# Two chosen experts per token in place of all sixteen, and a scan whose input product VectorE makes alone

## The edit

All 64 products of dt·x with B are made by DVE from PSUM; ACT's copies and POOL's products go. PE adds up the states of all four groups. The expert slots no longer run beside the scan.

Weights and tokens are no longer split. After the routing of a half, matmuls with a triangular matrix and with ones give each token its place in each of its two experts. POOL writes every token's row (128 floats) twice to a table in DRAM, with indirect DMAs of 128 rows, at places grouped by expert. A list of 31 tiles (the most that can be needed) is worked out on one partition, PE and SP load it into registers, and each tile of 128 rows of one expert is fetched, turned, projected, multiplied, turned back, projected down and stored to its place. When all tiles are stored POOL fetches the two rows of every token with 16 indirect DMAs, and PE multiplies them by diagonal matrices of the two weights, which also turns them back to channels on partitions.

```diff
-        def on_dve(k):
-            return k < LEAD_END and k % 2 == 1
...
+ROOM = BATCH * T
+TILES = (TOP_K * ROOM - E) // P + E
+ROWS = E * ROOM + 32 * P
+XIN, XGT, HID, HIDT, YOUT = 4, 3, 4, 3, 4
+STATE_SUM = (7, 6, 7, 6)
...
 @block.sync
-            for c in range(CHUNKS_W):
...
+            sp.dma_start(W[:, :, 0:F], gate_w.rearrange("e h f -> h e f")).then_inc(S["wg_in"], 16)
+            sp.dma_start(W[:, :, F:2 * F], up_w.rearrange("e h f -> h e f")).then_inc(S["wu_in"], 16)
...
+            sp.dma_start(filled, empty.rearrange("p (n c) -> p n c", n=1).broadcast_to(filled.shape)).then_inc(S["empty_d"], 16)
+            sp.wait_ge(S["tab_r"], 2)
+            at = [sp.value_load(first_row[0:1, i:i + 1], min_val=0, max_val=ROWS - P) for i in range(TILES)]
+            sp.wait_ge(S["put_d"], 16 * TOP_K * BLOCKS)
+            def fetch(i):
+                if i >= XIN:
+                    sp.wait_ge(S["xt_r"], i - XIN + 1)
+                sp.dma_start(xin[:, i % XIN, :], xg[bass.ds(at[i], P), :]).then_inc(S[f"xin_d{i % XIN}"], 16)
+            def store(i):
+                sp.wait_ge(S["yo_r"], i + 1)
+                sp.dma_start(xg[bass.ds(at[i], P), :], yout[:, i % YOUT, :]).then_inc(S[f"yout_d{i % YOUT}"], 16)
+            for i in range(TILES + XIN + 4):
+                if i < TILES:
+                    fetch(i)
+                if i >= XIN + 4:
+                    store(i - XIN - 4)
 @block.gpsimd
-            def scan_input(k):
...
+            def put_tokens(hb):
...
+                for b in range(BLK):
+                    for j in range(TOP_K):
+                        g.indirect_dma_start(xg, bass.IndirectOffsetOnAxis(slot[:, hb, j, b:b + 1], 0),
+                                             rows[:, hb, b, :], None).then_inc(S["put_d"], 16)
...
+            for i in range(YOUT):
+                pool.wait_ge(S[f"yout_d{i}"], 16 * len(range(i, TILES, YOUT)))
+            for hb in range(HALVES):
+                for b in range(BLK):
+                    for j in range(TOP_K):
+                        g.indirect_dma_start(got[:, BLK * hb + b, j, :], None, xg,
+                                             bass.IndirectOffsetOnAxis(slot[:, hb, j, b:b + 1], 0))\
+                            .then_inc(S[f"got_d{BLK * hb + b}"], 16)
 @block.scalar
-            def copy_b(k):
...
+            for i in range(ITEMS):
+                back(1, i)
+            a.preload_act_table_set("silu_and_others")
+            def gate(i):
+                act.wait_ge(S["gu_r"], i + 1)
...
+                a.activation(gated[:, i % 2], bank[GU[i % 3]][:, 0:F], ACT.Silu, bias=zero).then_inc(S["si_r"], 1)
 @block.vector
-            for c in range(ACT_ROUNDS, ACT_ROUNDS + 4):
-                round_weights(c)
...
+            for k in range(SCAN0, STEPS):
                 scan(k)
                 if k:
                     weigh(k - 1)
-                if on_dve(k + 2):
+                if k + 2 < STEPS:
                     input_on_dve(k + 2)
...
+            weigh(STEPS - 1)
+            for i in range(ITEMS):
+                back(1, i)
+            list_tiles()
...
+                v.tensor_copy(xgT[:, i % XGT, :], bank[TX][:, 0:P]).then_inc(S["xg_r"], 1)
...
+                v.tensor_tensor(hid[:, i % HID], gated[:, i % 2], bank[GU[i % 3]][:, F:2 * F], ALU.mult)\
...
+                v.tensor_copy(hidT[:, i % HIDT], bank[TURN[i % 2]][:, 0:F]).then_inc(S["hidt_r"], 1)
 @block.tensor
+            def turn_tokens(i):
+                pe.wait_ge(S[f"xin_d{i % XIN}"], 16 * (i // XIN + 1))
...
+                t.transpose(bank[TX][:, 0:P], xin[:, i % XIN, :], ident[:]).then_inc(S["xt_r"], 1)
+            def project(i):
...
+                mm(bank[GU[i % 3]][:], xgT[:, i % XGT, :], W[:].rearrange("p e f -> p (e f)")[:, bass.ds(of[i] * 2 * F, 2 * F)],
+                   "gu_r")
+            def turn_hidden(i):
...
+            def down(i):
...
+            turn_tokens(0)
+            for i in range(TILES + 3):
+                if i + 1 < TILES:
+                    turn_tokens(i + 1)
+                if i < TILES:
+                    project(i)
+                if i >= 2 and i - 2 < TILES:
+                    turn_hidden(i - 2)
+                if i >= 3:
+                    down(i - 3)
```

More of the change, by code:

```diff
@@ L140, in build @@
[L140 to L148, removed]
+        load = sb("load", [P, HALVES, E])
+        slot_f = sb("slot_f", [P, TOP_K, BLK])
+        slot = sb("slot", [P, HALVES, TOP_K, BLK], U32)
@@ new lines, in build @@
+        rows = sb("rows", [P, HALVES, BLK, C])
+        diag = sb("diag", [P, BLOCKS, TOP_K, P])
+        cnt = sb("cnt", [1, 2, E], I32)
+        ntile = sb("ntile", [1, E])
+        cum = sb("cum", [1, E])
+        past = sb("past", [1, SLOTS, E])
+        past_n = sb("past_n", [1, SLOTS, E])
+        tile_e = sb("tile_e", [1, SLOTS])
+        tile_0 = sb("tile_0", [1, SLOTS])
+        expert = sb("expert", [1, SLOTS], I32)
+        first_row = sb("first_row", [1, SLOTS], I32)
+        xin = sb("xin", [P, XIN, C])
@@ L150, in build @@
+        xgT = sb("xgT", [P, XGT, P])
+        gated = sb("gated", [P, 2, F])
+        hid = sb("hid", [P, HID, F])
+        hidT = sb("hidT", [P, HIDT, F])
+        yout = sb("yout", [P, YOUT, C])
+        got = sb("got", [P, BLOCKS, TOP_K, C])
+        ring = sb("ring", [P, 3 + 3 + 3 + 3, N])
+        dtx = sb("dtx", [P, GROUPS, N])
+        BC = sb("BC", [P, GROUPS, N], F32R)
+        u, h, hc, dA = (ring[:, 3 * i:3 * i + 3] for i in range(4))
         var_in_w = xc[:, 0, 0:P]
         unit = xc[:, 1, 0:32]
-        L = [chk[:, hb, 0:BLK * E].rearrange("p (b e) -> p b e", e=E) for hb in range(HALVES)]
@@ L154, in build, with part @@
-        oh = [chk[:, hb, BLK * E:3 * BLK * E].rearrange("p (j b e) -> p j b e", j=2, e=E) for hb in range(HALVES)]
+        def part(hb, a, n):
+            return chk[:, hb, a * BLK * E:(a + n) * BLK * E]
+        L = [part(hb, 0, 1).rearrange("p (b e) -> p b e", e=E) for hb in range(HALVES)]
+        oh = [part(hb, 1, 2).rearrange("p (j b e) -> p j b e", j=2, e=E) for hb in range(HALVES)]
+        chosen = [part(hb, 3, 1).rearrange("p (b e) -> p b e", e=E) for hb in range(HALVES)]
+        place = [part(hb, 4, 1).rearrange("p (b e) -> p b e", e=E) for hb in range(HALVES)]
@@ L155, in build @@
+        own = [part(hb, 5, 2).rearrange("p (j b e) -> p j b e", j=2, e=E) for hb in range(HALVES)]
         tn = xm
@@ L188, in build @@
-        S = {n: ctx.enter_context(nc.semaphore(n)) for n in names}
[L191 to L205, removed]
@@ L211, in build @@
+        names += [f"xin_d{i}" for i in range(XIN)] + [f"yout_d{i}" for i in range(YOUT)]
+        names += [f"got_d{i}" for i in range(BLOCKS)]
+        S = {n: ctx.enter_context(nc.semaphore(n)) for n in names}
         block = ctx.enter_context(nc.Block())
@@ L264, in _, with count @@
                             pattern=[[-1, P]], channel_multiplier=1).then_inc(S["ident_r"], 1)
[L266 to L276, removed]
+            g.memset(got[:], 0.0).then_inc(S["clear_r"], 1)
+            g.memset(ones[:], 1.0).then_inc(S["const2"], 1)
+            pool.wait_ge(S["const2"], 1)
+            g.affine_select(out=earlier[:], in_=ones[:], compare_op=ALU.is_gt, fill=0.0, base=0,
+                            pattern=[[1, P]], channel_multiplier=-1).then_inc(S["earlier_r"], 1)
+            def count(tile, pattern):
+                g.iota(tile, pattern=pattern, base=0, channel_multiplier=0,
+                       allow_small_or_imprecise_dtypes=True).then_inc(S["const2"], 1)
+            count(iota_e[:], [[0, BLK], [1, E]])
+            count(room_e[:], [[0, BLK], [ROOM, E]])
+            count(iota_i[:], [[1, SLOTS], [0, E]])
+            count(iota_r[:], [[P, SLOTS]])
             def scan_source(gr):
@@ L314, in _ @@
-            split_scaled(0)
-            for slot in range(FH * E):
-                k = beside(slot)
-                if k is not None and k + 1 < STEPS:
-                    scan_input(k + 1)
-                if slot % FH == 0:
-                    split_scaled(slot // FH + 1)
-                if k is not None:
-                    add_state(k - 1)
-                c = down_chunk(slot)
-                if c is not None:
-                    pool.wait_ge(S["wd_hi"], c + 1)
-                    es = slice(2 * c, 2 * c + 2)
-                    g.tensor_tensor(Wd_lo[:, es], Wd[:, es], Wd_hi[:, es].bitcast(F32), ALU.subtract)\
-                        .then_inc(S["wd_lo"], 1)
@@ new lines, in weight_tokens @@
+            def weight_tokens(hb):
+                pool.wait_ge(S["w1_r"], hb + 1)
+                for b in range(BLK):
+                    for j in range(TOP_K):
+                        g.tensor_scalar(diag[:, BLK * hb + b, j, :], ident[:], w01[:, hb, b, j:j + 1], None, ALU.mult)\
+                            .then_inc(S["diag_r"], 1)
+            for gr in range(GROUPS):
+                scan_source(gr)
+            put_tokens(0)
+            pool.wait_ge(S["ident_r"], 1)
```

(189 more changed lines are left out.)

411 lines of the change are left out of this document (121 added, 290 removed).

## The program it belongs to

```python
# Mamba, per chunk: 64 inner channels, 16 states, 256 steps in time
def step(h, inp):
    dt_t, B_t, C_t, x_t = inp
    dA = jnp.exp(dt_t[:, :, None] * A)
    h = dA * h + (dt_t * x_t)[:, :, None] * B_t[:, None, :]
    y = jnp.einsum('bds,bs->bd', h, C_t)
    return (h, y)
...
# then: gate, output projection, skip, layer norm, projection, residual

# experts: T = 1024 tokens, h = 128, E = 16, F = 256, TOP_K = 2
router_logits = x @ router_w.T
top_vals, top_idx = jax.lax.top_k(router_logits, TOP_K)
weights = jax.nn.softmax(top_vals.astype(jnp.float32), axis=-1)
combine = jnp.zeros((T, router_w.shape[0]), jnp.float32)
combine = combine.at[jnp.arange(T)[:, None], top_idx].set(weights)
def step(acc, ew):
    wg, wu, wd, ce = ew
    hid = jax.nn.silu(x @ wg) * (x @ wu)
    y = hid @ wd
    return (acc + ce[:, None] * y, None)
```

## Where the time went without the edit

| What | Value |
|---|---|
| Device time, three runs | 395.21, 392.84, 393.43 us |
| Median | 393.43 us |
| Span of the profiled execution (its device time is not listed apart from the three) | 389.8 us |
| PE busy | 338.6 us (87%) |
| DVE busy | 334.0 us (86%) |
| ACT busy | 196.5 us (50%) |
| POOL busy | 199.6 us (51%) |
| First and last start of a DVE scan instruction | 48.5 us, 254.7 us |
| DVE busy from 120 to 160 us | 39.9 us of 40 |
| PE busy from 320 to 380 us | 60.0 us of 60 |
| Scan instructions on DVE, 128 of them | 107.6 us in all, median 679 ns, mean 880 ns |

### Profiler output for the unedited kernel

The page is one execution under the profiler, slowest core; times in us unless marked ns, Lnnn a source line. Parts: engine busy times, 40 slices in busy tenths (PEclk is TensorE's granted clock), DMA queues, the critical chain, the costliest instruction groups (busy, mean ns, idle before and its releaser), DMA issues. The chain is left out here.

```text
span 389.8 us, 3634 instructions
## 1 busy us (share of the span) xinstructions
PE 338.6 (87%) x986; PEld 173.1 (44%) x986; DVE 334.0 (86%) x518; ACT 196.5 (50%) x303; POOL 199.6 (51%) x167
## 2 busy tenths in 40 slices
PE   8793769997979879877878778799998999999996
PEld 5420434432223222232334334345565667777774
DVE  2699999779999999999999999996769686667774
ACT  3974622243434544464745554236783366666661
POOL 4447661224232331321477777745562277888882
PEclk9987565557586999996989998899999999999999
DMA  6592000000000000000000000000000000000000
GB/s 201 168 280 90 2 1 1 0 0 1 0 3 0 0 0 0 1 2 0 0 0 2 0 0 2 0 0 1 2 1 0 1 29 0 1 2 0 0 3 27
DMA packets 6644, 7.95 MB, mean 20 GB/s; under 512 B 352, under 2 KB 5472, under 8 KB 6624
## 3 DMA queue, kind: packets, MB, share of 16 engines
q1 hardware_dynamic: 6480, 7.34, 6.3%
q10 hardware_dynamic: 144, 0.38, 0.3%
HBM read 7.20 MB, written 0.52 MB: 20 GB/s over the span
## 5 line engine op out<-in xcount | busy, mean ns | idle before, releaser
L650 DVE TENSOR_TENSOR_SCAN ring<-ring 128x256 f32<-128x256 f32 x128 | 107.6, 880 | 0.0
L288 POOL TENSOR_TENSOR ring<-dtx,ring 128x512 f32<-128x512 f32 x39 | 56.3, 1445 | 97.0 <-ACT ring L441 63.8
L808 PE MATMUL bank<-BC,sel 64*128 64x512 f32 x128 | 55.7, 592 | 33.9 <-DVE ring L661 23.0
L447 ACT ACTIVATE ring<-dt,cst,A 128x512 f32<-128x512 f32 x64 | 51.3, 809 | 52.7 <-DVE ring L650 52.2
L512 ACT ACTIVATE dt<-bank,cst 128x512 f32<-128x512 f32 x64 | 44.0, 687 | 58.1 <-PE bank L808 58.1
L808 PE MATMUL bank<-ring,ident 128*128 128x512 f32 x96 | 70.0, 818 | 0.3 <-DVE y L670 0.2
L808 PEld LDWEIGHTS bank<-BC,sel 64*128 64x128 f32 x128 | 20.9, 217 | 104.3 <-DVE ring L661 59.5
L748 DVE SCALAR_TENSOR_TENSOR dt<-dt,bank 128x512 f32<-128x512 f32 x64 | 43.8, 684 | 26.5 <-ACT dt L512 26.5
L301 POOL TENSOR_TENSOR xs_lo<-xc,xs_hi 128x512 fp32r<-128x512 f32 x32 | 43.7, 1364 | 28.0 <-ACT xs_hi L499 28.0
L661 DVE TENSOR_TENSOR ring<-ring,bank 128x512 f32<-128x512 f32 x63 | 41.9, 664 | 3.9 <-PE bank L808 3.8
L441 ACT ACTIVATE ring<-bank 128x512 f32<-128x512 f32 x39 | 22.9, 586 | 28.2 <-PE bank L808 28.2
(11 more groups left out here) (134 smaller groups left out, 561.0 us busy)
## 6 DMA issues: line engine op xcount, KB each, us to landing
ring<-gate_w SPq DMA_DIRECT2D x4, 256.0 KB, 5.0
ring<-up_w SPq DMA_DIRECT2D x4, 256.0 KB, 5.3
X<-x SPq DMA_DIRECT2D x2, 256.0 KB, 4.3
sq<-gate_w SPq DMA_DIRECT2D x2, 256.0 KB, 2.7
xm<-gate_w SPq DMA_DIRECT2D x2, 256.0 KB, 3.6
sq<-up_w SPq DMA_DIRECT2D x2, 256.0 KB, 3.5
xm<-up_w SPq DMA_DIRECT2D x2, 256.0 KB, 2.7
out<-X SPq DMA_DIRECT2D x2, 256.0 KB, 2.1
```

The source lines that it names most:

```text
L288: g.tensor_tensor(u[:, k % 3], dtx[:, k // NS, :], Bs[:, copies(k) % 3], ALU.mult)\
L447: a.activation(dA[:, k % 3], dt[:, k // NS, :], ACT.Exp, scale=A[:, s:s + 1], bias=zero)\
L650: v.tensor_tensor_scan(h[:, k % 3, t], dA[:, k % 3, t], u[:, k % 3, t], 0.0, ALU.mult, ALU.add).then_inc(S["scan_r"], 1)
L808: return t.matmul(o, w, r, start=start, stop=stop).then_inc(S[name], 1)
```

## A guess before measuring

DVE bounds the scan, PE the experts: scan end 222 us, chain 28, scatters 8 plus 2, tiles 65 plus 8, gathers 17 plus 2, combination and store 6 give 358 of span; with 3.6 and allowance 370, range 348 to 405.

## On the chip

The kernel now needs 7.2% less time.

The kernel after takes 363.35 us (median of three runs, 362.35 to 363.80) against 393.43 us before: ratio 0.928, 95% interval 0.916 to 0.940. The profiled execution has a span of 360.6 us, against 389.8.

A forecast was written before the change was run, and what follows sets the result against it.

The forecast's parts named there:

- The start: Before the scan: without the weight rounding, the first scan should start near 38 us, not 48.5.
- The scan: Scan stage, bound by DVE: 2.36 us a step, 151 us for 64 steps, ending near 222 us against 255 before.
- waits for PE: In the scan stage: DVE's waits for a slow PE, put at about 8 us.
- The chain after the scan: Between scan and scatters: second half's back work and routing as a serial chain of some 30 instructions, about 28 us.
- Scatters and gathers: Around the tiles: last eight scatters 8 us plus 2 to land; sixteen gathers after the tiles 17 plus 2.
- the start of the tiles: After chain and last scatters: the tiles start near 260 us.
- some allowance: Added at the end, on top of span and the 3.6 us to the median: register loads and the table.
- the tile: Expert stage on PE: 2.1 us a tile with gaps, 65 us for 31, and 8 to fill and drain.
- The end behind the tiles: After the last tile: sixteen gathers 17 plus 2 us, the combination and output store 6.
- the sum of 358 us of span: Whole kernel: scan, chain, scatters, tiles, gathers and combination added up to 358 us, before the 3.6 us and allowance.
- The strongest way to the other side: Tiles: idle PE enters at half clock, each tile nearly 4 us, kernel about 420; chance of slower overall 0.21.

## Review

### Why the prediction was right

**The main cause: the last 14 scan steps no longer share VectorE and GpSimd with dense expert work.** From the scan of step 50 to that of step 63 the kernel took 60.0 us before and 31.9 after. That is 28.1 of the 29.2 us by which the span shrank (389.8 to 360.6 us; the medians went from 393.43 to 363.35). The dense experts could leave that place because the sparse stage is so much smaller: 32 dense pieces (16 experts, two halves) of 4.7 us of PE each, as the trace of before has them from 300 to 380 us (34 half pieces in 80 us), give way to 31 tiles of 1.64 us. By that estimate about 150 us of PE work become 51. (PE's whole busy time went from 338.6 to 271.7 us.)

The timeline of DVE of the kernel before shows a step there:

```profile
205.65 0.68 DVE L748 SCALAR_TENSOR_TENSOR dt<-dt,bank 128x512 f32<-128x512 f32 x1
206.25 3.02 DVE L650 TENSOR_TENSOR_SCAN ring<-ring 128x256 f32<-128x256 f32 x2
209.19 0.66 DVE L762 TENSOR_TENSOR zs<-dt,bank 128x512 f32<-128x512 f32 x1
209.77 0.67 DVE L661 TENSOR_TENSOR ring<-ring,bank 128x512 f32<-128x512 f32 x1
210.36 0.68 DVE L744 TENSOR_TENSOR xc<-xm,bank 128x512 f32<-128x512 f32 x1
```

L748, L762 and L744 are expert work. POOL was at work beside the scans, with the sum of the states (L295) and the product with B (L288):

```profile
205.81 1.28 POOL L295 TENSOR_TENSOR y<-y,ring 128x512 f32<-128x512 f32 x1 [0.18 <-DVE ring L661]
207.05 1.67 POOL L288 TENSOR_TENSOR ring<-dtx,ring 128x512 f32<-128x512 f32 x1
```

A step takes 4.7 us there and 2.36 after the change. Added up by start times over the 60.0 and the 31.9 us, DVE's expert instructions took 18.9 us before and are gone; the scans took 31.5 us and take 15.8, since a pair beside POOL's product, or its product and sum, takes 2.4 to 3.0 us and one alone 1.26; and the products with B, now DVE's, add 7.2 us.

**What the runs separate, and what they do not.** With half of the products given back to GpSimd in the new kernel the stretch took 31.6 us, and the kernel 0.923 of the time before, like the whole change (0.928). With the products of steps 0 to 49 alone moved to VectorE in the kernel before, it took 1.015, and the stretch, where GpSimd still made the products, 60.1 us. So the move of the products in the first 50 steps brings nothing. But no run took the dense experts away and left GpSimd the last 14 products and the sum of the states of the last group, as the kernel before had them. An estimate from the sums above: 18.9 of the 28.1 us belong to VectorE's expert work, and up to 8.5 (15.7 less 7.2) may belong to the scan part of the change. That PE's expert work shrank because nothing is split any more does not fit the rows: a split product of 512 columns was three matmuls, which followed one another every 0.23 us, 0.68 in all, and a product is 0.86 us now.

**Why nothing shows at the end.** From the last step's scan to the end the kernel took 136.4 us before and 140.2 after. Work that had run beside the dense experts now stands alone (the second half's projection, norms and routing, 32.1 us), and so does work that had not existed (scatters, register loads and first fetch, 24.4 us; gathers and combination, 28.5 us).

**The start.** The first scan began at 40.1 us instead of 48.5. VectorE's rounding of weights, gone now, had taken about 10 us there; no run removed it alone. The figure also moves from run to run. In the new kernel and the four runs that share its scan code, the first scan began between 37.6 and 40.4 us, steps 0 to 50 took 148.4 to 152.1 us (144.9 before), and the last step's scan began between 218.8 and 222.0. The stretch from step 50 to step 63 took 31.9 us in each of the five.

**The scan.** The prediction put 64 steps of 2.36 us, the first scan near 38 us and the end near 222; the trace has 2.36, 40.1, and 222.9 us for the end of the last product with C. This held because the price came from start times in a dense stretch and not from durations. It had put waits for PE at about 8 us; between 40 and 220 us DVE was idle for 6.9 in all.

**The chain after the scan.** The second half's projection, norms and routing were predicted at 28 us; they took about 30, from the last product with C to the places of the last tokens.

**Scatters and gathers.** No row of before had a price for an indirect DMA; the prediction took half of a direct one's landing, about 1.05 us. Measured: one every 1.26 us on POOL, and 2.2 to 2.5 to land. The guess was 0.2 us too low for each of the 24 on the path (the last eight scatters, all 16 gathers), 5 us. The Trainium skill, "DMA: Bandwidth & Descriptors", section "Anatomy of one DMA — SWDGE (gpsimd) path", gives a fixed cost of about 2.0 us for one DMA and a part that grows with the bytes; worked out for the 64 KB here, that is an estimate of 2.15 us. The landings of 2.2 to 2.5 us agree with it, and the 1.26 us at which the DMAs follow one another is not in that figure.

**The step that was mis-sized: the start of the tiles.** The prediction had them near 260 us and left register loads and the table to "some allowance" of about 8 us, added at the end. They started at 276.9. The last scatter landed near 265 and the first fetch needed 1.8, so the register loads cost nearly 10: 31 on SyncE at 0.55 us each, and 31 on TensorE beside them. With both replaced by constants the kernel took 352.6 us; with SyncE's alone spread over the tiles, 363.5, because TensorE's own block lasted just as long; with both spread, 354.4.

**The mis-sized term that paid for it: the tile.** A tile was predicted at 2.1 us, and all 31 at 73 with fill and drain; measured were 1.64 and 55.2. The start times in the steady state give 0.86 us for the 512 columns of gate and up (0.82 was assumed), but 0.11 for the turn of the tokens and 0.22 for the two turns of the hidden values (0.2 and 0.4 were assumed, by columns), 0.45 for down (0.4), and no gap at all (0.3 was assumed). That 0.82 came so near 0.86 is luck. The row that it was read from, 818 ns, has 96 instructions for 48 products: it is the mean duration of one of the two matmuls that make a product, at both clocks and with the pipelined end. By start times at full clock one of the two takes 0.43 us. A turn is one matmul, which is why turns cost half of what the columns said. With 16 tiles instead of 31 the stretch was 24.5 us shorter, 15 times 1.635: the tiles are serial and PE alone bounds them. The end behind the tiles was predicted at 25 us and took 28.5. Too early a start of the tiles by 17 us and too long a tile stage by 18 cancelled. It is by this luck that the sum of 358 us of span met 360.6; the 8 us of allowance on top made the forecast 370 for a measured 363.4.

**The strongest way to the other side** was a PE that stays at half clock in the tiles, 420 us. PE did come out of a long idle stretch at half clock (0.50 from 252 to 277 us, 0.51 from 276 to 283), and was granted 1.00 from 283 to 328. The window of the first tiles (length, busy by engine in the order PE, PEld, DVE, ACT, POOL, granted clock, DMA share, GB/s):

```profile
276.00:283.00 7.00, 5.64 (x10) 2.56 (x11) 1.73 (x6) 0.95 (x2) 0.00 (x0) 0.51 0.20 56
```

The first projections follow one another in 1.97, 1.92 and 1.68 us. With only a token turn between them they would need 0.97 at full clock (0.11 and 0.86, from the steady state), and the third, with two turns of hidden values, 1.2; so the low clock costs about 2.4 us here, an estimate. Why the clock stayed at 0.50 through 20 us of full busy in the scan of the kernel before (60 to 80 us), and not here, is open.

**What of the scan part stays open.** Moving the products of steps 0 to 49 cost 5 us in the kernel before, 3.3 of them ahead of the first scan, and giving half of all products back made no measurable difference in the new one. That pairs of scans meeting a GpSimd product give back what the product saves is seen in the traces (2.29 us for 1.26, 0.60 saved); how much of the balance is due to PE's waits at the lower clock was not separated.

### What to carry to other kernels

When sparse work replaces dense work, write down what ran beside the dense work: it comes back as serial time. Here about 100 us less of expert work on PE gave 29, and those 29 came from a stretch that VectorE bounded. Price a dense stretch by differences of start times, and count how many instructions of a row make up one product. Look for everything that is issued once per tile ahead of the first tile; register loads belong inside the tile loop of every engine that needs them, and moving SyncE's alone gained nothing. Before you take GpSimd's help for VectorE, see whether it would read SBUF while VectorE runs an instruction with two inputs in SBUF.

### What the runs showed of the hardware

- A register load of a table entry costs SyncE 0.55 us (0.27 the load, 0.15 the operation on the registers after it, the rest the range check and gaps), 17 to 18 us for 31; TensorE needs about 20 us for its 31 in one block (with SyncE's loads spread, first tile at 278.3 us and table ready at 257.4), and its loads leave the tile at 1.64 us when they are spread over tiles that keep its array busy.
- Indirect DMAs of 128 rows of 512 bytes follow one another on POOL every 1.26 us, whether they scatter or gather, and land 2.2 to 2.5 us after their issue.
- A turn of 128 columns on PE takes 0.11 us in the steady state, where 128 of the 512 columns of a product take 0.21: a turn is one matmul in the trace (31 for 31 tiles), a product two (62 for 31 tiles, 0.43 us each).
- A pair of scans with both inputs in SBUF takes 1.26 us alone and 2.3 to 3.0 us beside GpSimd instructions that read two tiles of SBUF (1.45 where they overlap only in part).
- The fill of the table in DRAM with zeros (10,240 KB) landed 38.6 us after its issue, long before the first scatter needed it.
